# Residual LSTM and RNN in one kernel: the last three RNN steps with fp32 states and weights in one product, with products of zeros between them

**Profile.** How to read it: one execution, slowest core, us unless ns; L and a number is a source line. 1 busy time by engine, 2 the same in 40 slices (tenths; PEclk the granted TensorE clock), 3 DMA queues, 4 the chain that set the end, 5 groups by cost and what they waited for, 6 DMA issues and landing times.

```text
span 2211.3 us, 147678 instructions
## 1 busy us (share of the span) xinstructions
PE 2145.1 (97%) x63548; PEld 1769.4 (80%) x63548; DVE 2118.6 (96%) x11050; ACT 1699.3 (77%) x5919; POOL 115.3 (5%) x143
## 2 busy tenths in 40 slices
PE   3799999999999999999999999999999999999996
PEld 1688888888888888888888888888888888888885
DVE  6899999999999999999999999999999999999997
ACT  3677777777777777777777777777777777777775
POOL 4000000000000000000000000000000000000000
PEclk9899999999999999999999999999999999999998
DMA  5000000000000000000000000000000000000000
GB/s 216 3 23 23 19 13 24 19 23 23 19 14 20 22 23 19 23 14 18 24 24 19 23 14 19 23 23 19 23 14 19 23 23 19 24 13 19 24 14 12
DMA packets 16729, 53.84 MB, mean 24 GB/s; under 512 B 2256, under 2 KB 2384, under 8 KB 14800
## 3 DMA queue, kind: packets, MB, share of 16 engines
q1 hardware_dynamic: 16080, 44.41, 5.4%
HBM read 27.62 MB, written 16.78 MB: 20 GB/s over the span
## 4 chain that ended last, share of the span: by engine, by line
PE 95%; DVE 3%; issue 1%; ACT 1%; DMA 1%; POOL 0%; SPq 0%; DVEq 0%; ACTq 0%; POOLq 0%
PE in_ps L244 25%; PE rec_first_ps L244 21%; PE rec_second_ps L244 20%; PE rnn_ps L244 20%; PE c_ps L244 10%; DVE wh_part L452 1%; DMA x_sb<-xT 1%; ACT wh_part L662 0%; DVE turned L483 0%; DVE wh_parts L452 0%; POOL x_sums L211 0%; ACT wh_parts L662 0%; DVE uv L509 0%; DVE largest_slice L407 0%; DVE pre_sb L489 0%
## 5 line engine op out<-in xcount | busy, mean ns | idle before, releaser
L244 PE MATMUL rec_first_ps<-wh_part,h_parts 128*32 128x256 f16 x16352 | 545.2, 274 | 21.7 <-DVE h_parts L536 21.3
L244 PE MATMUL rec_second_ps<-wh_part,h_parts 128*32 128x256 f16 x16352 | 544.6, 273 | 0.0
L244 PEld LDWEIGHTS rec_first_ps<-wh_part,h_parts 128*32 128x32 f16 x16352 | 378.1, 96 | 105.7 <-issue 26.8
L244 PEld LDWEIGHTS rec_second_ps<-wh_part,h_parts 128*32 128x32 f16 x16352 | 454.4, 97 | 0.5
L244 PE MATMUL in_ps<-wx_sums,x_sums 128*32 128x256 f32 x6096 | 401.6, 379 | 1.3 <-ACT rec_first_ps L673 0.7
L693 ACT ACTIVATE gates_cell<-gate_ps,unscale 128x128 f32<-128x128 f32 x511 | 187.6, 367 | 206.2 <-DVE gate_ps L489 206.2
L244 PE MATMUL rnn_ps<-wh_parts,h_parts 128*32 128x256 f16 x8176 | 322.0, 273 | 11.0 <-DVE h_parts L568 11.0
L244 PE MATMUL rnn_ps<-wx_sb,y 128*32 128x128 f32 x8192 | 322.1, 273 | 1.7 <-ACT rnn_ps L684 1.7
L244 PEld LDWEIGHTS rnn_ps<-wx_sb,y 128*32 128x32 f32 x8192 | 252.7, 110 | 81.5 <-ACT rnn_ps L684 1.9
L684 ACT ACTIVATE rnn_ps<-rnn_ps,mask_scaled 128x256 f32<-128x256 f32 x511 | 227.4, 445 | 84.2 <-DVE turned L550 68.9
L244 PEld LDWEIGHTS in_ps<-wx_sums,x_sums 128*32 128x32 f32 x6096 | 206.1, 110 | 101.5 <-issue 1.4
(11 more groups left out here) (92 smaller groups left out, 3365.0 us busy)
## 6 DMA issues: line engine op xcount, KB each, us to landing
x_sb<-xT SPq DMA_DIRECT2D x32, 512.0 KB, 4.0
yT<-y SPq DMA_DIRECT2D x64, 256.0 KB, 2.2
wh_sb<-wh SPq DMA_DIRECT2D x5, 1024.0 KB, 9.0
wx_sb<-wx SPq DMA_DIRECT2D x5, 1024.0 KB, 14.4
b_sb<-b SPq DMA_DIRECT2D x1, 256.0 KB, 2.7
b_sb<-b SPq DMA_DIRECT2D x1, 64.0 KB, 11.7
h_first<-h0T SPq DMA_DIRECT2D x1, 32.0 KB, 11.3
```

The source lines that it names most:

```text
L244: last = nc.tensor.matmul(out[QUAD * q:QUAD * (q + 1)], states, weights(q), start=False, stop=True, tile_position=(0, QUAD * q), skip_grou ...
```

**Starting point.**

| what | us |
|---|---|
| median of three runs (lowest, highest) | 2211.55 (2210.9, 2212.5) |
| the profiled execution, its own time | 2213.11 |
| the span of its trace | 2211.3 |
| TensorE busy (share of the span) | 2145.1 (97%) |
| VectorE busy | 2118.6 (96%) |
| ScalarE busy | 1699.3 (77%) |
| mean granted TensorE clock, share of full speed | 0.993 |

**Reference program.**

```python
def lstm(x, h0, Wx, Wh, b):            # layer 0
    xW = einsum('ntd,dk->tnk', x, Wx) + b
    # a step: a = xw_t + h @ Wh; i, f, o = sigmoid of three quarters, g = tanh of the last
    # c = f * c + i * g; h = o * tanh(c)

def rnn(x, h0, Wx, Wh, b):             # layer 1
    xW = einsum('ntd,dh->tnh', x, Wx) + b
    # a step: h = tanh(h @ Wh + xw_t)

x = x + lstm(x, cond, L0_Wx, L0_Wh, L0_b)
x = x + rnn(x, cond, L1_Wx, L1_Wh, L1_b)
```

**Patch.** The last three steps (s = 509 to 511, `DIRECT` = 509) no longer split state and weights. Their product takes `h_first` and `wh1_sb` in fp32, as step 0 does, and writes 128 columns of the bank (`direct_ps`). `tanh1` writes the states 508 to 511 straight into `h_first`; the states 508 to 511 get no fp16 parts, so `state1_high` and `state1_low` are not issued for them, and TensorE waits for `h1_full_done` in place of `h1_ready`. For s = 509 to 511 the seed is 128 columns wide and unscaled, the transpose is 128x128, `halve1` is left out, and `tanh1` has a constant 1.0 as its scale. Step 508 keeps its fp16 product and its 256 columns.

`keep_busy` is new: after the recurrent products of s = 507, 508, 509 and 510 TensorE multiplies zeros by zeros (fp16, 512 columns, four matmuls to a group) into the bank `in0_ps[0]`, which nothing reads any more, 6, 7, 5 and 5 groups. These matmuls wait for nothing and release nothing.

```diff
+DIRECT = STEPS - LAG + 1
+BUSY_GROUPS = (6, 7, 5, 5)
...
+        turned1_flat = turned1[:, :].rearrange("p b r n -> p (b r n)")
+        turned1_direct = turned1_flat[:, 0:COLS1]
...
+        direct_ps = rnn_ps[:, 0:COLS1]
...
             def recurrent1(s):
-                if s:
+                if s >= DIRECT:
+                    pe.wait_ge(h1_full_done, s)
+                elif s:
                     pe.wait_ge(h1_ready, s)
                 for k in range(SUB):
-                    if s:
+                    if s >= DIRECT:
+                        last = tiles(direct_ps, h_first[:, k], lambda q: wh1_sb[:, k, q])
+                    elif s:
                         last = tiles(rec1_ps, h1_parts[:, k], lambda q: wh1_parts[:, k, q].rearrange("p b w c -> p (b w c)"))
...
+            def keep_busy(groups):
+                for i in range(groups):
+                    for q in range(QUADS):
+                        nc.tensor.matmul(in0_ps[0][QUAD * q:QUAD * (q + 1), :], zeros[:, 0:2 * BATCH], zeros[:, :],
+                                         start=True, stop=True, tile_position=(0, QUAD * q))
...
                     recurrent1(s)
+                    if STEPS - 1 <= t < STEPS + LAG - 1:
+                        keep_busy(BUSY_GROUPS[t - STEPS + 1])
...
             def turn1(s):
                 dve.wait_ge(rec1_done, s + 1)
-                nc.vector.transpose(turned1[:, :].rearrange("p b r n -> p (b r n)"), rec1_ps).then_inc(turned1_done, 1)
+                out, in_ = (turned1_direct, direct_ps) if s >= DIRECT else (turned1_flat, rec1_ps)
+                nc.vector.transpose(out, in_).then_inc(turned1_done, 1)
...
             def add1(s):
-                dve.wait_ge(half1_done, s + 1)
-                nc.vector.tensor_tensor(slices(pre1[:, :]), half1[:, :, 0], half1[:, :, 1], ALU.add).then_inc(pre1_done, 1)
+                if s >= DIRECT:
+                    dve.wait_ge(turned1_done, s + 1)
+                    rows = turned1_direct.rearrange("p (b r n) -> p b r n", r=2, n=BATCH)
+                else:
+                    dve.wait_ge(half1_done, s + 1)
+                    rows = half1
+                nc.vector.tensor_tensor(slices(pre1[:, :]), rows[:, :, 0], rows[:, :, 1], ALU.add).then_inc(pre1_done, 1)
...
-                    if sums_early:
+                    if sums_early and s < DIRECT:
                         halve1(s)
...
-                if rnn:
+                if rnn and s < DIRECT - 1:
                     state1_high(s)
...
-                if rnn:
+                if rnn and s < DIRECT - 1:
                     state1_low(s)
...
-                own = (mask_scaled[1] if s else mask_half)[:, s % PAIR:s % PAIR + 1]
-                nc.scalar.activation(rec1_by_part, in1_by_part(s // PAIR % 2), ACT.Copy, scale=own).then_inc(seed1_done, 1)
+                own = (mask if s >= DIRECT else mask_scaled[1] if s else mask_half)[:, s % PAIR:s % PAIR + 1]
+                out, in_ = (direct_ps, in1_ps[s // PAIR % 2]) if s >= DIRECT else (rec1_by_part, in1_by_part(s // PAIR % 2))
+                nc.scalar.activation(out, in_, ACT.Copy, scale=own).then_inc(seed1_done, 1)
...
             def tanh1(s):
                 act.wait_ge(pre1_done, s + 1)
-                nc.scalar.activation(h1_full[:, :], pre1[:, :], ACT.Tanh,
-                                     scale=unscale[1][:, :] if s else 1.0).then_inc(h1_full_done, 1)
+                out, in_ = h1_full[:, :], pre1[:, :]
+                if s >= DIRECT - 1:
+                    out, in_ = h_first[:, :, 0:BATCH], in_.rearrange("p (b n) -> p b n", n=BATCH)
+                nc.scalar.activation(out, in_, ACT.Tanh,
+                                     scale=unscale[1][:, :] if 0 < s < DIRECT else 1.0).then_inc(h1_full_done, 1)
```

More of the change, by code:

```diff
@@ L575, in add_y1 @@
                     dve.wait_ge(y1_out[slot], 16 * (s // GROUP // 2))
+                if s >= DIRECT - 1:
+                    dve.wait_ge(h1_full_done, s + 1)
+                h1 = h_first[:, :, 0:BATCH] if s >= DIRECT - 1 else slices(h1_full[:, :])
                 nc.vector.tensor_tensor(y1[:, slot, :, s % GROUP], y0[:, s // PAIR % Y0_PAIRS, :, s % PAIR],
-                                        slices(h1_full[:, :]), ALU.add).then_inc(y1_done, 1)
+                                        h1, ALU.add).then_inc(y1_done, 1)
             for t in range(END):
```

**Forecast.** The prediction took the tail as serial, every RNN-step instruction on the path, with TensorE's clock falling in gaps. Terms 1.14 + 0.58 - 0.44 + 2.08 - 0.04 + 0.91 gave 4.23 us, taken as 4.1: 2207.4 us, range 2206.3 to 2210.4.

**Effect.** New time over old: 0.9985, so close to no change.

The changed kernel took 2208.41 us, the median of 21 runs (2206.97 to 2210.13); the kernel before took 2211.93 us on the same chip (21 runs, 2210.09 to 2214.1). The ratio is 0.9985, with a 95% interval from 0.9978 to 0.9991: 3.5 us less, by the interval 2.0 to 4.9. The profiled execution of the change took 2208.15 us, its span is 2206.4.

The account below looks back on a forecast made before the run.

**What to carry to other kernels.**

In a serial tail of small steps every instruction is on the path, so it pays to count the chain's instructions there even if the same trade might lose in the busy part of the kernel: TensorE is 97% busy over the span, and an fp32 product holds it for 0.87 us (2197.20 to 2198.07) where the fp16 one holds it for 0.45 (2194.96 to 2195.41). No run here tried that. The idle gaps of this tail also let TensorE's clock fall, and where it falls is not the same in each execution: one trace of it is one draw, so take a second before pricing what the clock costs. Here the products of zeros in TensorE's gaps cost nothing while they ended before the state was there, and 0.216 us for each group beyond that.

**What the runs showed of the hardware that was not expected.**

The granted clock of the first microseconds is not to be read from the windows. The same stretch, in the trace of before

```profile
10.00:20.00 10.00, 1.08 (x8) 0.23 (x8) 6.67 (x7) 4.09 (x11) 2.84 (x4) 1.00 1.03 410
```

and in that of the change

```profile
10.00:20.00 10.00, 1.08 (x8) 0.23 (x8) 6.65 (x7) 4.09 (x11) 2.85 (x4) 0.50 1.03 412
```

shows 1.00 and 0.50, while its one product (at 18.64) took 1.08 us in both. The same form took 0.64 some 28 us later, and the zeros at the start follow one another at 0.43 for 512 columns in both traces, where 0.216 is the full clock: it was 1.2 GHz in either. Whether a trace's windows show this stretch as 1.00 or as 0.50 makes the two levels of the mean clock above: the 0.50 runs from about 8 to 35 us, and half of that is 0.006 of the span.

From the end of an instruction to the TensorE product that waits for it there were 0.05 us in some places (the seed to the input product, the low part of 507 to the product of 508) and 0.14 to 0.15 in others (tanh to each fp32 product, with and without zeros ahead of it). It is not the engine that decides: VectorE has both, 0.06 ahead of the product of 507 in before (2192.36 + 0.22 to 2192.64) and 0.15 ahead of that of 509. For the product of 508 the 0.05 is an upper bound, as TensorE had only just finished streaming the input product. In these orders the products with 0.14 to 0.15 wait for state and seed together and those of 507 and 508 for the state alone, but the input product waits for the seed and two more with 0.05. What decides was not tried.
